# Group norm and windowed attention on eight cores: statistics aggregated in two parts, TensorE run ahead of the second part, an early exponential, the first scores ahead of the third piece

## The edit

The statistics are aggregated in two parts: the first 48 loads right after their statistics, the last 16 at the end. Two matmuls, with averages weighted 3/4 and 1/4, add up the two parts. TensorE runs 40 transposes of the identity from the moment when 61 of the 64 loads are read (before: 14, after the averaging matmul), and 12 more behind the second averaging matmul. ScalarE does one exponential of a single column ahead of its first piece. In the three pieces ahead, the scores of side 0 of step 0 stand before the projections of the third piece, with their bias and exponentials in the lists of VectorE and ScalarE at the same place.

```diff
+STAT_PARTS = (0, 3 * STAT_LOADS // 4, STAT_LOADS)
-WARM_UP = 14
+WARM_UP, STAY_WARM = 40, 12
+EARLY = 2
...
             pe.wait_ge(avg_in, 1)
-            nc.tensor.matmul(o_bank[:, 0:2], group_avg[:], moments[:], start=True, stop=True).then_inc(avg_out, 1)
+            nc.tensor.matmul(o_bank[:, 0:2], group_avg[:, 0], moments[:, 0], start=True, stop=False)
+            pe.wait_ge(stat_read, STAT_LOADS - 3)
             for m in range(WARM_UP):
                 nc.tensor.transpose(t_bank[:, 0:PARTS], ident[:], ident[:])
+            pe.wait_ge(avg_in, 2)
+            nc.tensor.matmul(o_bank[:, 0:2], group_avg[:, 1], moments[:, 1], start=False, stop=True).then_inc(avg_out, 1)
+            for m in range(STAY_WARM):
+                nc.tensor.transpose(t_bank[:, 0:PARTS], ident[:], ident[:])
...
             for n in range(AHEAD):                    # TensorE
+                if n == EARLY:
+                    scores(0, 0)
                 project_k(n)
...
-                    if J < ALL_QUADS:
+                    if J < ALL_QUADS and (J, side) != (0, 0):
                         scores(J, side)
...
+            nc.scalar.activation(row_sum[:, 0, 0:1], ident[:, 0:1], ACT.Exp)
             act.wait_ge(bias_ready, 1)
             for n in range(AHEAD):                    # ScalarE
+                if n == EARLY:
+                    exps(0, 0)
+                    exps(0, 1)
                 keep_k(n)
                 bias_q(n)
...
-                    if J < ALL_QUADS:
+                    if J < ALL_QUADS and (J > 0 or i > 1):
                         exps(J, i)
...
-            def channel_statistics():
-                for n in range(STAT_LOADS):
+            def channel_statistics(part):
+                n0, n1 = STAT_PARTS[part:part + 2]
+                for n in range(n0, n1):
...
-            then(nc.vector.bn_aggr(moments[:], stats.rearrange("p a s -> p (a s)")))
+                dve.wait_ge(stat_read, n1)
+                m = moments[:, part]
+                then(nc.vector.bn_aggr(m, stats[:, n0 * STAT_PIECES:n1 * STAT_PIECES].rearrange("p a s -> p (a s)")))
+                then(nc.vector.tensor_tensor(var_eps[:], m[:, 0:1], m[:, 0:1], ALU.mult))
+                nc.vector.tensor_tensor(m[:, 1:2], m[:, 1:2], var_eps[:], ALU.add).then_inc(avg_in, 1)
+            for part in range(2):
+                channel_statistics(part)
...
                 if n > 0:                             # VectorE, pieces ahead
                     keep_v(n - 1)
+                if n == EARLY:
+                    add_bias(0, 0)
+                    add_bias(0, 1)
...
-                if live:
+                if live and J > 0:
                     add_bias(J, 0)
                     add_bias(J, 1)
```

More of the change, by code:

```diff
@@ L93, in build @@
         ident = sb("ident", [PARTS, PARTS])
-        group_avg = sb("group_avg", [PARTS, PARTS])
+        group_avg = sb("group_avg", [PARTS, 2, PARTS])
         head_mask = sb("head_mask", [PARTS, 2])
         edge_block = sb("edge_block", [PARTS, 2])
-        moments = sb("moments", [PARTS, 2])
+        moments = sb("moments", [PARTS, 2, 2])
         var_eps = sb("var_eps", [PARTS, 1])
@@ L673, in channel_statistics @@
                     ins.then_inc(stat_read, 1)
-            channel_statistics()
-            dve.wait_ge(stat_read, STAT_LOADS)
-            then(nc.vector.bn_aggr(moments[:], stats.rearrange("p a s -> p (a s)")))
-            then(nc.vector.tensor_tensor(var_eps[:], moments[:, 0:1], moments[:, 0:1], ALU.mult))
-            nc.vector.tensor_tensor(moments[:, 1:2], moments[:, 1:2], var_eps[:], ALU.add).then_inc(avg_in, 1)
+                dve.wait_ge(stat_read, n1)
[5 more added lines that the diff above has]
+                channel_statistics(part)
             nc.vector.memset(k_all[:, :, 0].rearrange("p g b k -> p g (b k)"), 0.0)
@@ L820 @@
         "ident_d": np.eye(PARTS, dtype=np.float32),
-        "group_avg_d": (group_of[:, None] == group_of[None, :]).astype(np.float32) / GROUP_CH,
+        "group_avg_d": np.ascontiguousarray(np.stack([
+            (group_of[:, None] == group_of[None, :]).astype(np.float32) * np.float32((n1 - n0) / STAT_LOADS / GROUP_CH)
+            for n0, n1 in zip(STAT_PARTS, STAT_PARTS[1:])], axis=1)),
         "head_mask_d": np.where(head_of[:, None] % 2 == np.arange(2)[None, :], np.float32(-SCALE), np.float32(0)),
```

## What the kernel has to compute

```python
def _gn(v, G=32, eps=1e-5):                    # group norm: 32 groups of 4 channels
    g = v.reshape(B_, G, C_ // G, H_, W_)
    m = jnp.mean(g, axis=(2, 3, 4), keepdims=True)
    s = jnp.var(g, axis=(2, 3, 4), keepdims=True)
    return ((g - m) / jnp.sqrt(s + eps)).reshape(v.shape)

# x: (2, 128, 256, 256) f32;  result: x + attention(_gn(x))
proj = xt @ w_in.T + b_in                      # tokens in 4x4 blocks; 8 heads of 32
...                                            # k, v of a block: its 3x3 neighbours, 144 keys
scores = jnp.einsum('bhvnqd,bhvnkd->bhvnqk', q, k) * scale + amask
attn = jax.nn.softmax(scores, axis=-1)
out = jnp.einsum('bhvnqk,bhvnkd->bhvnqd', attn, v)
...
out = out @ w_out.T + b_out
```

## Where the time went without the edit

| what | value |
|---|---|
| time, median of three runs | 934.46 us |
| the profiled execution's own time | 934.98 us |
| its span, slowest core (core 1); all cores | 933.0 us; 923.3 to 933.0 us |
| busy: ScalarE, VectorE, TensorE, GpSimd | 82%, 81%, 80%, 69% |
| DMA share of 16 engines, 100 to 115 us | 1.00 |
| ScalarE busy, 120 to 140 us; 180 to 200 us | 8.41 us; 19.14 us |
| chain that ended last: ScalarE; DMA | 70%; 11% |

### Its profile

One profiled execution on the slowest core, in us unless ns is written; L12 is line 12 of the kernel. 1 busy time (PEld: TensorE's weight loads), 2 busy tenths in 40 slices (PEclk: granted clock), 3 DMA queues, 4 the chain that ended last, 5 costly groups with the idle time before them and its releaser, 6 DMA issues.

```text
span 933.0 us, 43228 instructions; the slowest of 8 cores (923.3 to 933.0 us)
## 1 busy us (share of the span) xinstructions
PE 742.5 (80%) x16556; PEld 596.2 (64%) x16556; DVE 754.0 (81%) x3364; ACT 765.6 (82%) x2977; POOL 639.1 (69%) x1706
## 2 busy tenths in 40 slices
PE   0000078999899999999999999999999999998986
PEld 0000076787777777777777777777777777777764
DVE  5688847888788888888888888888888888888874
ACT  0000038999999999999999999999999999999995
POOL 5150016667677778887877787788787888887773
PEclk9999999999999999999999999999999999999999
DMA  8999914224214231423242323232333233222101
GB/s 242 313 343 324 337 32 135 69 60 138 59 46 133 48 93 46 138 48 89 51 138 49 93 51 117 70 92 49 91 92 91 50 93 94 48 51 71 26 15 47
DMA packets 44589, 97.38 MB, mean 104 GB/s; under 512 B 10208, under 2 KB 29152, under 8 KB 41312
## 3 DMA queue, kind: packets, MB, share of 16 engines
q1 hardware_dynamic: 42528, 94.47, 33.7%
q10 hardware_dynamic: 1856, 0.15, 0.1%
HBM read 52.11 MB, written 8.39 MB: 65 GB/s over the span
## 4 chain that ended last, share of the span: by engine, by line
ACT 70%; DMA 11%; PE 10%; DVE 3%; issue 3%; POOL 1%; SPq 1%; ACTq 0%; DVEq 0%; POOLq 0%
ACT probs L519 39%; ACT pt_sb L526 16%; DMA k_all<-x_image_d 10%; ACT q_all L508 5%; ACT k_all L496 5%; ACT o_parts L536 5%; PE s_bank L390 2%; PE o_bank L435 2%; PE t_bank L407 2%; PE kq_bank L340 2%; DVE q_diag L671 1%; PE y_bank L447 1%; PE v_bank L365 1%; DVE probs L724 1%; POOL probs L625 1%
## 5 line engine op out<-in xcount | busy, mean ns | idle before, releaser
L625 POOL TENSOR_SCALAR probs<-probs,inv_sum 128x144 f32<-128x144 f32 x1024 | 390.2, 397 | 176.3 <-DVE inv_sum L733 169.0
L519 ACT ACTIVATE probs<-probs,minus_max 128x144 f32<-128x144 f32 x1024 | 411.6, 407 | 17.6 <-DVE minus_max L724 15.9
L724 DVE CUSTOM_DVE_ANT_0 probs<-s_bank,bias_all 128x144 f32<-128x144 f32 x1024 | 252.8, 302 | 38.3 <-PE s_bank L390 29.5
L407 PE MATMUL t_bank<-ident,probs 128*128 128x128 f32 x1024 | 204.7, 282 | 57.5 <-ACT pt_sb L526 52.1
L526 ACT ACTIVATE pt_sb<-th_bank 64x256 f32<-64x256 f32 x512 | 191.3, 374 | 6.9 <-PE t_bank L407 2.4
L614 POOL TENSOR_TENSOR q_diag<-q_all,head_mask 128x128 f32<-128x128 f32 x512 | 188.6, 400 | 11.2 <-ACT q_all L508 11.2
L519 ACT ACTIVATION_READ_ACCUMULATOR probs<-probs,minus_max 128x1 f32 x1024 | 195.9, 191 | 0.0
L407 PEld LDWEIGHTS t_bank<-ident,probs 128*128 128x128 f32 x1024 | 116.3, 141 | 123.6 <-POOL probs L625 104.1
L390 PE MATMUL s_bank<-k_all,q_diag 64*32 64x144 f32 x8192 | 187.1, 289 | 5.8 <-DVE minus_max L724 3.8
L740 DVE COPY pt_sb<-t_bank 128x512 f32<-128x512 f32 x256 | 171.8, 671 | 1.9 <-PE t_bank L407 1.9
L733 DVE RECIPROCAL inv_sum<-row_sum 128x2 f32<-128x2 f32 x512 | 83.5, 163 | 76.6 <-ACT probs L519 68.2
(11 more groups left out here) (49 smaller groups left out, 775.1 us busy)
## 6 DMA issues: line engine op xcount, KB each, us to landing
k_all<-x_image_d SPq DMA_DIRECT2D x64, 512.0 KB, 11.2
v_all<-v_stage SPq DMA_DIRECT2D x288, 64.0 KB, 2.1
v_all<-v_all SPq DMA_DIRECT2D x98, 128.0 KB, 2.4
x_band<-x_d SPq DMA_DIRECT2D x9, 1024.0 KB, 5.5
y_strip<-x_own_d SPq DMA_DIRECT2D x8, 1024.0 KB, 5.3
out_d<-y_strip SPq DMA_DIRECT2D x7, 1024.0 KB, 4.7
v_all<-v_all SPq DMA_DIRECT2D x14, 160.0 KB, 2.7
out_d<-y_strip SPq DMA_DIRECT2D x1, 768.0 KB, 3.9
```

The costliest lines, as they stand in the source:

```text
L407: mm = nc.tensor.transpose(keys_first[:, place, r], probs[:, J % 2, pair, r, cb:cb + TILE_CB].rearrange("p c b k -> p (c b k)"), ident[:])
L519: nc.scalar.activation(w, w, ACT.Exp, bias=minus_max[:, J % 2, n:n + 1], scale=-1.0, accum_out=row_sum[:, J % 2, n:n + 1]).then_inc(exp_do ...
L625: nc.gpsimd.tensor_scalar(w, w, inv_sum[:, J % 2, n:n + 1], 1.0, ALU.mult, ALU.mult).then_inc(normed, 1)
L724: nc.vector.tensor_tensor_reduce(out=window(J % 2, i, r), in0=s_bank[r][:, WIN_KEYS * (i % 2):WIN_KEYS * (i % 2 + 1)].rearrange("p (c k) - ...
```

## A guess before measuring

Statistics paced by the image's loads, then ScalarE from about 150 us, carry the span, with a serial bridge between. Savings of 2.7 + 1.5 + 1.75 + 1.28 = 7.2 us less 0.8 leave about 6.5: 928.0 us, between 925.0 and 932.0.

## On the chip

About level: a run takes 0.49% less time than it did.

The change takes 931.03 us as a median against 935.49 us of the kernel before beside it; the ratio is 0.9951 with a 95% interval of 0.9936 to 0.9966, so it is faster by about 0.5%, or 4.6 us by the ratio. The medians are of all seven executions of each kernel, of which one before and two after ran with one die at a lower granted clock (966 to 978 us), and the ratio is taken without these.

A forecast was written before the change was run, and what follows sets the result against it.

The forecast's parts named there:

- The bridge: Serial stretch between the statistics and ScalarE's stage: 2.7 + 1.5 + 1.75 + 1.28 = 7.2 us saved, 0.8 us given back.
- the overrun: 40 transposes, part at 0.22 us, end near 118.5 us, second part of the statistics ready about 117.7: 0.8 us back.
- Two-part aggregation: Behind the last load: a quarter of the 3.63 us stays, some 2.7 us leave the path, VectorE's slack absorbs most.
- Transposes out of the way and TensorE fast: After the averaging matmul: transposes ending in time give 1.5 us; warmed-up bias matmuls and first k projection about 1.2 and 0.55.
- The early exponential: Ahead of ScalarE's first piece: its table load of 1.28 us is taken earlier.
- The early scores I count as nothing: Step 0: two exponential pairs sooner, third piece some 2 us later, VectorE still waits for v until 141.55 us; net nothing.
- The strongest way to the other side: All transposes at 0.22 us (8.8 us), loads delayed 3 us, third piece costing 2 us: about 938 us; slower has chance 0.04.

## Review

### Why the prediction was right in its direction and its gain too large

**The main cause.** The change makes the kernel 0.5% faster (ratio 0.9951, 0.9936 to 0.9966; 931.03 against 935.49 us) because the bridge, the serial stretch from the start of the last aggregation to ScalarE's first copy of k, shrinks from 12.62 to 6.17 us as the mean of the eight cores. The stretch behind it, the fill, up to the third pair of exponentials of step 0 (the first of side 1, which the change leaves in its place), grows by 1.49 us; the 64 steps take the same 775.2 us before and after, so the rest of the shift reaches the end.

**The forecast.** It said 928.0 us, between 925.0 and 932.0 us, a gain of about 6.5 us. The time lay inside the range; the gain was smaller, 4.6 us by the ratio (3.2 to 6.0 us by its interval). The cores' mean end came 5.06 us sooner in the two profiled executions, and 3.9 us sooner (928.0 to 924.1 us) over 28 executions of the kernel before and eight of the change in a second measurement.

**The bridge, forecast at 7.2 us less 0.8 us for the overrun (the transposes ending later than the second part of the statistics), came out, in part by luck.** It lost 7.1 us on the slowest cores of the two profiles (from 116.34 to 129.36 us before, from 116.29 to 122.23 us after), which is the sum without the overrun, and 6.45 us as the mean of the cores. The 0.63 us between them is only for 0.2 us the overrun: the other 0.4 us is that TensorE had become faster inside the bridge on two of the cores already before, which the forecast did not have. Term by term:

- Two-part aggregation, forecast 2.7 us: the last aggregation took 1.02 instead of 3.63 us, so 2.6 us. The first part took 2.75 us in the stream of loads and delayed nothing that can be seen: the last aggregation started at 115.50 us as a mean in both, and at 114.70 us when the change was run again.
- Transposes out of the way and TensorE fast, forecast 1.5 + 1.75 us less 0.8 us for their overrun, 2.45 us: with the 40 transposes taken out of the changed kernel the bridge took 8.68 us, so they are worth 2.3 to 2.5 us as a mean. The cores whose bridge had neither an overrun nor an early rise of TensorE show 3.1 us (9.08 against 5.94 us), near the 3.25 us without the overrun. On the slowest core the bias matmuls began 0.04 us behind the norm instead of 1.5 us; the 12 took 1.50 instead of 2.35 us and the first projection of k 0.83 instead of 1.50 us. The overrun differed from core to core, since the 40 transposes took from 5.9 to 7.1 us: none on the slowest core, where TensorE waited 0.30 us for the second part, 0.9 us on core 3, 0.2 us as a mean. With the scores put back the mean overrun was 0.8 us.
- The early exponential, forecast 1.28 us: no table load stands before the first copy of k any more. Without the transposes the bridge was still 3.94 us shorter than before, which is 2.6 us of aggregation and 1.3 us of table load. The Trainium skill, page "ScalarE: Activation LUTs", section "What ACT_TABLE_LOAD costs", gives about 1283 ns for the load, which the trace confirms (1.28 us). It adds a drain of about 1380 ns for a switch of sets, which this trace does not show: before the change ScalarE did nothing until the load at 128.07 us, and the first copy began 0.01 us behind it.

**The step that failed: "The early scores I count as nothing".** They cost 2.4 us: with the scores put back behind the third piece and all else of the change kept, the stretch from ScalarE's first copy of k to the third pair of exponentials took 10.91 us as a mean instead of 13.3 us, the cores' mean end came 2.4 us sooner (921.7 instead of 924.1 us) and the ratio was 0.9922 (0.9893 to 0.9952). The early scores alone, put into the kernel before, lengthened that stretch from 11.83 to 13.43 us. The 1.49 us between the kernels before and after is the net of this cost and of 0.9 us that the rest of the change takes out of the same stretch (11.83 to 10.91 us).

The forecast had seen that the third piece would come some 2 us later, and then excused it: VectorE would in any case wait for the DMA that places v, as it did until 141.55 us in the trace. So long a wait, 2.24 us, was one of the slowest core alone. Four others waited there 0.6 to 0.8 us before the change and three not at all, and on these three the third pair already came 10.8 us behind the first copy of k. With everything of the change but the early scores no core waited for that DMA at the copy of the fourth piece's v, and all took 10.8 to 11.2 us. So the delay was not hidden. On the slowest core after the change it runs like this: the scores need q spread by GpSimd (1.48 us, done 1.5 us behind the end of ScalarE's copy of the second piece's q). TensorE stands still for them 1.8 us with the third piece's matmuls behind them in its list. ScalarE then does two pairs of exponentials (1.71 us) before it copies the third piece's k and q, the fourth piece's projection waits 1.5 us for that copy, VectorE 2.4 us for its v, and the third pair's bias stands behind that copy of v. The two pairs start 0.8 us sooner behind the first copy of k (7.2 instead of 8.0 us, against the kernel with the scores put back) and the third 2.4 us later.

**The strongest way to the other side**, with all 40 transposes at the slow rate, the loads delayed by 3 us and a third piece late by 2 us, came true only in its last part: the transposes took 5.9 to 7.1 us, not 8.8, and the loads ended no later.

**What stays open.** Single cores need from 772 to 780 us for the steps, whatever the kernel, and which core is the slowest changes from run to run. What makes them differ was not looked into; that this scatter is why the same kernel measured 0.9951 and 0.9968 is likely, but not shown. Why no core waits for the DMA of v any more with the scores put back stays open too.

### What to carry to other kernels

Look first for the serial bridge between two saturated stages: what was taken out of it came through to the end here within the scatter of the runs, whether by doing three quarters of an aggregation inside the stream, by running TensorE until the data are there, or by a table load in idle time. Work moved ahead "to fill an idle engine" must not wait for something in a list that also feeds the next pieces: here the first scores waited for GpSimd with the third piece's projections behind them, and the next exponentials paid for it. A wait that seems to hide a delay has to be looked up on all cores, since it may be long on only one of them. And where a change is worth 0.5%, the mean end of all cores over all executions shows what the time of the slowest core does not.

### What had not been expected of the hardware

The granted clock does not show TensorE's slow start. The weight loads of the 14 transposes on the slowest core before, and of the 12 behind the second averaging matmul on the slowest core after:

```profile
120.70 3.04 PEld L328 LDWEIGHTS t_bank<-ident 128*128 128x128 f32 x14
```

```profile
117.89 1.38 PEld L336 LDWEIGHTS t_bank<-ident 128*128 128x128 f32 x12
```

That is 0.217 and 0.115 us for one, a ratio of 1.9 and so about that of the levels of 1.2 and 2.4 GHz. Before the change the slow durations last until the first piece is projected (six matmuls of k 1.50 us at 126.49 us, 0.95 us at 131.07 us), with the engine busy almost without a break from 120.5 us; after it, 40 transposes stand ahead of the fast ones. The granted clock reads 1.00 from 115 to 140 us before and from 115 to 125 us after. The durations have to be read, not that column. The Trainium skill, page "TensorE: Matmul & The Clock Gate", section "Seeing it yourself", warns that such records can be unreliable, and this trace agrees.

With the early scores the granted clock fell on six of the eight cores between 125 and 135 us, behind TensorE's wait for GpSimd; on three when the change was run again (120 to 135 us), on five with the early scores alone (130 to 140 us), and with the scores put back on none. Stretches of the whole change, core 2 (us, busy PE, PEld, DVE, ACT, POOL, granted clock, DMA share, GB/s):

```profile
125.00:130.00 5.00, 4.18 (x48) 3.96 (x49) 1.75 (x10) 2.89 (x12) 0.76 (x3) 0.66 0.35 88
```

The same stretch and core with the scores put back:

```profile
125.00:130.00 5.00, 4.11 (x106) 3.28 (x98) 3.60 (x21) 3.61 (x17) 2.70 (x8) 1.00 0.37 91
```

It cost at most 0.2 us: with the whole change the third pair came 13.26 to 13.44 us behind the first copy of k on the six cores, and 13.22 and 13.26 us on the two whose clock read 1.00. The slower projections of the third piece ran beside ScalarE's two pairs of exponentials, so the fourth piece's v waited less for TensorE instead (0.94 us on core 2, 2.40 us on core 5).
